# A place for each task in the common order, and no filler matmuls between scores and routing steps

### What does this kernel compute?

```python
q, k, v = x @ Wq.T, x @ Wk.T, x @ Wv.T             # 16 heads of 8
attn = softmax(where(causal, q k^T / sqrt(8), -inf))
x = layernorm(x + (attn @ v) @ Wo.T)
scores = sigmoid(x @ router_w.T)                   # 64 experts in 8 groups
# group score = sum of its two best (scores + bias); 4 groups stay; 8 experts are chosen;
# coef = 2.5 * score / sum of the chosen scores
h = silu(x @ Wg[e]) * (x @ Wu[e]) * coef[:, e]     # for all 64 experts, width 64 each
out = sum_e h @ Wd[e] + silu(x @ SWg) * (x @ SWu) @ SWd
x = layernorm(x + out)
```

### Which lines change?

The formulas of places (one spacing per kind of task, one set for the steady stretch and one for the start) are replaced by tables: for each kind, one place for each of its tasks, in units of an expert unit from the start of the sequence's experts. Sequences 0, 1 and 2 have tables of their own (FIRST, SECOND, THIRD with EXPERTS_FIRST, EXPERTS_SECOND, EXPERTS), 3 to 7 share STEADY, and the last has EXPERTS_LAST. The list is sorted by place as a whole. In the tables the first expert product (g at -3.109) stands behind all 20 routing steps of sequence 0, behind 36 mx and 22 st tasks and one pv of sequence 1, and behind the input load of sequence 2. By the old formulas about 40 mx, 25 st, 2 pv of sequence 1 and the first projections of sequence 2 stood ahead of it. FILL becomes 0 for mx, st and tk; the 8 and the 24 at the start stay. coefT transposes two token tiles at a time, so its result has 128 rows of 256 columns, and its store takes two transfers; the small transpose of the maxima (mT) takes all 128 columns.

```diff
-HEAD = {'mx': (0.1, 0.43, 0.75), 'st': (0.15, 0.222, 0.7), 'mask': 0.82}
...
-STEADY_ARGS = (-55.75, -46.0, 2, -64.5, (-59.15, -52.9, -49.4, -47.4, 0.3), -10.25, 0.27)
...
+FIRST = {
+    "ld": (-62.251,),
+    "q": (-55.073,),
...
+    "x1T": (-14.64,),
+    "router": (-13.977,),
+    "tk": (-13.742, -12.227, -11.661, -11.638, -11.309, -11.207, -11.182, -10.975, -10.32, -10.271, -9.272,
+        -8.993, -8.777, -8.041, -7.991, -7.484, -7.212, -6.557, -6.262, -4.561,),
+    "coefT": (-2.11,),
+    "c": (0.241, 1.761,),
+}
...
+EXPERTS_FIRST = {
+    "g": (-3.109, 0.214, 1.961, 3.004, 4.126, 4.893, 5.607, 7.031, 8.275, 9.27, 10.463, 11.117, 11.711, 13.966,
...
+def places_of(table):
+
+    return [(at, kind, i) for kind, ats in table.items()
+            for i, at in (ats.items() if type(ats) is dict else enumerate(ats))]
+
+
+def order():
+
+    out = [(at, kind, 0, i) for at, kind, i in places_of(WEIGHTS)]
+    for n in range(B):
+        experts = EXPERTS_LAST if n == B - 1 else (EXPERTS_FIRST, EXPERTS_SECOND, EXPERTS)[min(n, 2)]
+        for table in ((FIRST, SECOND, THIRD, STEADY)[min(n, 3)], experts):
+            out += [(n * UNITS + at, kind, n, i) for at, kind, i in places_of(table)]
     return [(kind, n, i) for _, kind, n, i in sorted(out, key=lambda x: x[0])]
...
-FILL = dict(mx=1, st=1, tk=1)
+FILL = dict(mx=0, st=0, tk=0)
 FILL_BEFORE, FILL_START = 8, 24
...
-    ALL = Segment(prologue_order() + order(0, B - 1, range(B)))
+    ALL = Segment(order())
...
-        max_parts = sb("max_parts", [P, MAX_PARTS, HG * NT], BF16)
+        max_parts = sb("max_parts", [P, P // (HG * NT), HG * NT], BF16)
...
-                        sp.dma_start(coef_dram[par], coef_T[:, :]).then_inc(coef_stored, 16)
+                        for t in range(2):
+                            sp.dma_start(coef_dram[par].rearrange("e (k t q) -> t e k q", t=2, q=P)[t],
+                                         coef_T[t * E:(t + 1) * E, :].rearrange("e (k q) -> e k q", q=P))\
+                                .then_inc(coef_stored, 16)
...
-                        for t in range(NT):
-                            mm = pe.transpose(ob[0:E, t * P:(t + 1) * P], chosen[:, t, :], id_sb[:, :])
+                        for tt in range(NT // 2):
+                            mm = pe.transpose(ob[:, tt * P:(tt + 1) * P],
+                                              chosen[:, 2 * tt:2 * tt + 2, :].rearrange("p t e -> p (t e)"), id_sb[:, :])
```

More of the change, by code:

```diff
@@ L118 @@
[L118 to L124, removed]
-STEADY_ARGS = (-55.75, -46.0, 2, -64.5, (-59.15, -52.9, -49.4, -47.4, 0.3), -10.25, 0.27)
-PACKED_ARGS = ((5.5, 10.496, 1.05, -3.25, (2.6, 4.3, 7.839, 10.9, 0.55), 27.773, 0.094), (22.25, 27.5, 1.1, 13.708, (22.25, 24.5, 26.1, 28.35, 0.05), 56.25, 0.22))
-STEADY = attention_places(*STEADY_ARGS, HEAD, GROUP, TAIL)
@@ L131 @@
[L131 to L136, removed]
 def split_down(n, u):
     return u % 2 == 1 and n < B - 1
[L144 to L159, removed]
@@ L162, in order @@
[L162 to L170, removed]
-    return [(kind, n, i) for _, kind, n, i in sorted(out, key=lambda x: x[0])]
[L174 to L182, removed]
@@ L185 @@
-FILL = dict(mx=1, st=1, tk=1)
+FIRST = {
+    "ld": (-62.251,),
+    "q": (-55.073,),
+    "qsplit": (-51.205, -50.706,),
+    "k": (-49.975,),
+    "ksplit": (-49.204, -48.08,),
[14 rows of a table added]
+    "mask": (-40.691, -37.011, -36.486, -36.316, -31.602, -30.905, -30.852, -30.065, -28.052, -27.453, -26.353,
+        -24.965, -20.864, -20.752, -20.116, -20.01,),
+    "pv": (-36.159, -29.859, -24.782, -19.372,),
+    "ot": (-34.39, -26.342, -24.516, -18.692,),
+    "on": (-32.38, -25.354, -19.59, -17.844,),
+    "ldtok": (-32.604,),
+    "attT": (-17.743,),
+    "oproj": (-16.777,),
+    "ln": (-16.752, -15.97, -15.885,),
+    "x1": (-15.574, -15.416, -15.304, -15.219,),
+    "x1T": (-14.64,),
[5 more added lines that the diff above has]
+}
@@ new lines @@
+SECOND = {
+    "ld": (-72.431,),
+    "q": (-71.761,),
+    "qsplit": (-69.767, -69.62,),
+    "k": (-69.341,),
+    "ksplit": (-68.987, -68.461,),
[14 rows of a table added]
+    "mask": (-51.293, -47.529, -46.076, -45.517, -40.832, -35.645, -33.87, -32.974, -24.099, -23.934, -22.722,
+        -22.096, -16.697, -16.691, -15.517, -15.024,),
+    "pv": (-44.902, -32.83, -21.468, -13.176,),
+    "ot": (-42.733, -29.97, -18.4, -11.442,),
+    "on": (-41.026, -24.135, -17.153, -11.43,),
+    "ldtok": (-15.158,),
+    "attT": (-9.71,),
+    "oproj": (-9.318,),
+    "ln": (-9.091, -8.868, -8.802,),
+    "x1": (-8.269, -8.101, -7.735, -7.584,),
+    "x1T": (-6.658,),
+    "router": (-6.093,),
+    "tk": (-5.967, -5.294, -5.088, -4.888, -4.804, -4.613, -4.529, -4.07, -4.024, -3.696, -3.176, -2.903,
+        -2.266, -2.124, -1.994, -1.569, -1.337, -1.043, -0.832, -0.462,),
+    "coefT": (0.602,),
+    "c": (1.97, 3.066,),
+}
@@ new lines @@
+THIRD = {
+    "ld": (-69.126,),
+    "q": (-64.593,),
+    "qsplit": (-64.516, -63.774,),
+    "k": (-63.046,),
+    "ksplit": (-61.851, -59.558,),
[14 rows of a table added]
+    "mask": (-43.8, -40.697, -40.139, -37.962, -35.887, -32.19, -30.751, -30.574, -26.893, -24.812, -23.687,
+        -22.382, -17.542, -15.778, -15.169, -14.246,),
+    "pv": (-37.757, -29.662, -21.453, -13.916,),
+    "ot": (-36.0, -29.022, -19.731, -13.167,),
+    "on": (-35.93, -22.008, -14.259, -12.851,),
+    "ldtok": (-18.927,),
+    "attT": (-9.651,),
+    "oproj": (-9.263,),
+    "ln": (-9.154, -9.13, -8.785,),
+    "x1": (-8.304, -8.217, -8.044, -7.422,),
+    "x1T": (-6.503,),
+    "router": (-5.595,),
+    "tk": (-5.247, -5.101, -4.922, -4.83, -4.399, -4.25, -4.098, -3.968, -3.801, -3.551, -3.218, -3.178, -2.583,
+        -2.255, -1.815, -0.987, -0.612, -0.4, -0.355, -0.348,),
+    "coefT": (0.226,),
+    "c": (0.242, 1.86,),
+}
@@ new lines @@
+STEADY = {
+    "ld": (-85.024,),
+    "q": (-64.276,),
+    "qsplit": (-63.926, -63.598,),
+    "k": (-63.291,),
+    "ksplit": (-63.054, -61.989,),
[14 rows of a table added]
+    "mask": (-42.72, -41.975, -40.138, -38.01, -36.074, -34.179, -31.772, -30.834, -27.264, -25.448, -23.995,
+        -22.349, -18.294, -17.54, -14.875, -13.43,),
+    "pv": (-37.635, -30.07, -21.68, -13.413,),
+    "ot": (-36.709, -28.446, -18.915, -12.538,),
+    "on": (-35.97, -28.113, -14.881, -11.248,),
+    "ldtok": (-9.793,),
+    "attT": (-9.763,),
+    "oproj": (-9.208,),
+    "ln": (-8.993, -8.92, -8.91,),
+    "x1": (-7.888, -7.834, -7.673, -7.492,),
+    "x1T": (-6.527,),
+    "router": (-5.889,),
+    "tk": (-5.622, -5.422, -5.132, -5.055, -4.955, -4.572, -4.277, -4.029, -3.737, -3.562, -3.294, -2.876,
+        -2.764, -2.519, -1.826, -1.664, -1.385, -1.165, -0.833, -0.65,),
+    "coefT": (0.101,),
+    "c": (0.36, 1.513,),
+}
@@ new lines @@
+EXPERTS_FIRST = {
[25 rows of a table added]
+    "fin": (34.99,),
+    "finT": (35.38,),
+    "ln": {3: 35.463, 4: 35.613, 5: 35.942},
+    "finx": (36.69, 36.77, 37.539, 39.396,),
+}
+EXPERTS_SECOND = {
[25 rows of a table added]
+    "fin": (34.722,),
+    "finT": (34.948,),
+    "ln": {3: 35.615, 4: 36.202, 5: 36.84},
+    "finx": (37.71, 37.769, 39.111, 46.946,),
+}
+EXPERTS = {
[25 rows of a table added]
+    "fin": (35.023,),
+    "finT": (35.171,),
+    "ln": {3: 35.23, 4: 35.628, 5: 35.634},
+    "finx": (36.26, 37.209, 37.362, 41.234,),
+}
+EXPERTS_LAST = {
[21 rows of a table added]
+    "fin": (86.494,),
+    "finT": (86.639,),
+    "ln": {3: 89.451, 4: 91.074, 5: 91.399},
+    "finx": (92.632, 93.567, 99.558, 104.396,),
+}
@@ new lines @@
+WEIGHTS = {
+    "wld": (-56.531, -56.384, -47.421, -46.872, -42.585, -41.341, -40.132, -39.275, -25.529,),
+    "chunk": (-49.604, -47.209, -45.46, -44.958, -41.133, -40.296, -35.179, -34.642, -24.091,),
+}
+def places_of(table):
[7 more added lines that the diff above has]
+            out += [(n * UNITS + at, kind, n, i) for at, kind, i in places_of(table)]
+    return [(kind, n, i) for _, kind, n, i in sorted(out, key=lambda x: x[0])]
@@ L280, in build @@
         x1T = sb("x1T", [P, S])
-        coef_T = x1T[0:E, :]
+        coef_T = x1T[:, 0:S // 2]
         th = sb("th", [P, NT, E])
@@ L497, in tasks @@
                         after(sp, seg, ob_free, BANK_O, task)
-                        sp.dma_start(coef_dram[par], coef_T[:, :]).then_inc(coef_stored, 16)
+                        for t in range(2):
+                            sp.dma_start(coef_dram[par].rearrange("e (k t q) -> t e k q", t=2, q=P)[t],
+                                         coef_T[t * E:(t + 1) * E, :].rearrange("e (k q) -> e k q", q=P))\
+                                .then_inc(coef_stored, 16)
                     if kind == "c":
-                        after(sp, seg, coef_stored, ("coefT",), ("coefT", n, 0), 16)
+                        after(sp, seg, coef_stored, ("coefT",), ("coefT", n, 0), 16 * 2)
                         before = ("h", n, 2 * i - 2) if i >= 2 else ("h", n - 1, UNITS - 3 + 2 * i)
@@ L576, in tasks @@
```

(7 more changed lines are left out.)

### What did one profiled run look like?

The page is one execution under the profiler, slowest core; times in us unless marked ns, Lnnn a source line. Parts: engine busy times, 40 slices in busy tenths (PEclk is TensorE's granted clock), DMA queues, the critical chain, the costliest instruction groups (busy, mean ns, idle before and its releaser), DMA issues.

```text
span 992.6 us, 16009 instructions
## 1 busy us (share of the span) xinstructions
PE 944.1 (95%) x4986; PEld 578.9 (58%) x4998; DVE 763.6 (77%) x2373; ACT 453.0 (46%) x866; POOL 601.9 (61%) x651
## 2 busy tenths in 40 slices
PE   5799989999999999999999999999999999999996
PEld 2244556665666655666566655666566656665663
DVE  4665767789967997789967997789967996478665
ACT  3354435454454445454554454554454545533221
POOL 2532127766676657766676657766576657765553
PEclk8799999999999999999999999999999999999999
DMA  8542044322633344332633254432633222332431
GB/s 290 154 153 60 26 133 165 112 95 83 216 98 121 105 152 146 126 97 84 215 98 120 88 167 140 132 98 78 216 104 120 88 94 97 116 129 72 135 118 62
DMA packets 62675, 121.68 MB, mean 123 GB/s; under 512 B 6528, under 2 KB 34048, under 8 KB 62080
## 3 DMA queue, kind: packets, MB, share of 16 engines
q1 hardware_dynamic: 62592, 120.67, 37.7%
HBM read 98.37 MB, written 22.02 MB: 121 GB/s over the span
## 4 chain that ended last, share of the span: by engine, by line
PE 69%; DVE 20%; issue 4%; DMA 3%; ACT 2%; POOL 1%; SPq 0%; POOLq 0%; DVEq 0%
PE acc L659 10%; PE st L589 6%; PE ob L601 6%; PE sm L571 6%; PE pu L530 5%; PE pg L530 5%; PE pu L532 5%; PE pu L531 5%; PE pg L531 4%; PE pg L532 4%; DVE max_out L961 4%; DVE hid L1029 3%; PE acc L526 3%; DVE hid L1020 2%; PE acc L644 2%
## 5 line engine op out<-in xcount | busy, mean ns | idle before, releaser
L773 POOL TENSOR_TENSOR hid<-hid,coef_b 128x512 f32<-128x512 f32 x240 | 308.8, 1287 | 172.6 <-DVE hid L1029 135.6
L961 DVE CUSTOM_DVE_ANT_0 max_out<-sm,causal_sb 128x128 bf16<-128x128 f32 (+3 forms) x512 | 237.3, 485 | 101.1 <-PE sm L571 99.9
L722 ACT ACTIVATE hid<-pg 128x512 f32<-128x512 f32 x243 | 145.2, 597 | 317.1 <-PE pg L532 316.4
L1020 DVE SCALAR_TENSOR_TENSOR hid<-hid,pg 128x512 f32<-128x512 f32 x243 | 166.3, 684 | 73.8 <-ACT hid L722 73.7
L694 ACT ACTIVATE probs<-st 128x512 f32<-128x512 f32 (+1 forms) x384 | 187.4, 526 | 30.2 <-PE st L589 28.3
L777 POOL TENSOR_TENSOR hid_lo<-hid,hid_hi 128x512 fp32r<-128x512 f32 x112 | 143.7, 1283 | 70.1 <-ACT hid_hi L729 68.9
L1029 DVE TENSOR_TENSOR hid<-hid,pu 128x512 f32<-128x512 f32 x235 | 160.3, 682 | 8.7 <-PE pu L532 5.0
L571 PE MATMUL sm<-k_stack,q_stack 72*128 72x128 bf16 (+3 forms) x512 | 137.8, 310 | 14.4 <-DMA k_stack<-k_rows_dram 10.0
L759 POOL TENSOR_SCALAR_AFFINE_SELECT probs<-probs 128x256 f32<-128x256 f32 x256 | 102.0, 422 | 73.7 <-ACT probs L694 73.2
L530 PE MATMUL pg<-x_hi,wg_hi 128*128 128x512 f32 x240 | 140.7, 586 | 1.5 <-DVE hid L1020 1.3
L659 PE MATMUL acc<-hid,wd_sb 128*128 128x512 f32 x246 | 125.8, 592 | 0.4 <-DVE hid L1038 0.4
(11 more groups left out here) (160 smaller groups left out, 1326.8 us busy)
## 6 DMA issues: line engine op xcount, KB each, us to landing
coef_b<-coef_dram SPq DMA_DIRECT2D x128, 512.0 KB, 3.9
q_rows_dram<-qk_parts SPq DMA_DIRECT2D x24, 384.0 KB, 3.3
k_rows_dram<-qk_parts SPq DMA_DIRECT2D x24, 384.0 KB, 3.6
q_stack<-q_rows_dram SPq DMA_DIRECT2D x64, 144.0 KB
k_stack<-k_rows_dram SPq DMA_DIRECT2D x64, 144.0 KB
xT_sb<-in_xT SPq DMA_DIRECT2D x8, 256.0 KB, 4.0
y<-in_x SPq DMA_DIRECT2D x8, 256.0 KB, 4.2
out<-out_sb SPq DMA_DIRECT2D x8, 256.0 KB, 2.7
```

Source lines behind the costliest of these rows:

```text
L722: act.activation(hid_of(n, i), gate_bank(n, i)[:, :], ACT.Tanh, scale=0.5).then_inc(tanh_done, 1)
L773: pool.tensor_tensor(hid_of(n, i), hid_of(n, i), coef_b[:, half % 2, j, :], ALU.mult)\
L961: last = dve.tensor_tensor_reduce(out=max_out[:, seg.nth(BANK_SM, task) % 2, col:col + wide], in0=sm_of(seg, task)[:, col:col + wide], in1 ...
L1020: dve.scalar_tensor_tensor(hid_of(n, i), hid_of(n, i), 1.0, gate_bank(n, i)[:, :], ALU.add, ALU.mult).then_inc(a_done, 1)
```

### How fast was the old version?

| What | us |
| --- | --- |
| median of three runs | 992.98 |
| the profiled execution, its own time | 994.74 |
| its span | 992.6 |
| TensorE matmul busy | 944.1 (95%) |
| VectorE busy | 763.6 (77%) |
| ScalarE busy | 453.0 (46%) |
| GpSimd busy | 601.9 (61%) |
| filler products, total | 73.2 |
| filler products in 0 to 25, 25 to 50, 50 to 75 us | 10.35, 14.33, 12.07 |
| filler products in 75 to 100, 100 to 125, 125 to 150 us | 15.42, 15.50, 5.54 |
| mean granted TensorE clock | 0.987 of 2.4 GHz |

### What was predicted before the run?

The prediction took TensorE as full with filler ahead of the first expert product, mostly covering slack, and 98 per cent busy in the steady stretch. Sum: 993 - 15 + 4 + 3 - 2 = 983 us, range 966 to 999.

### What happened to the run time?

Run time went down by 2.5%.

The kernel takes 968.7 us (median of four, 965.66 to 970.28) against 993.0 us before: a ratio of 0.975, 95% interval 0.9722 to 0.9778, 24.3 us less. The profiled execution took 967.46 us with a span of 965.7 us, 26.9 us less than the span before.

The account below looks back on a forecast made before the run.

Parts of the forecast that it names:

- Filler out of the start gives 15 us: Ahead of the first expert product: at most about 21 us of filler can leave the path, 15 us counted as gain.
- The clock takes 4 us back: In the start: without filler the clock sits between 1.2 and 2.4 GHz, mostly hidden by VectorE's pace; 4 us lost.
- Tasks moved behind the first expert product cost 3 us net: Second and third sequences' attention left for the steady stretch, TensorE 98 per cent busy, is paid in full: 3 us net.
- Two transposes of the coefficients for four gain 2 us: In coefT: two transposes for four at 0.47 us save 0.24 us eight times, 2 us gained.
- The steady order has under 2 per cent of idle to gain, and nothing was put there: In the steady stretch: the order itself has under 2 per cent of idle to gain, put at nothing.
- The strongest way to a slower time, 1005 us by scattered places,: Start no shorter at lower clock; TensorE waits for VectorE, 1.5 per cent more of 850 us: 1005 us; slower overall 0.21.

### Why was the prediction right in direction and wrong in reason and size?

The prediction said faster, 983 us, 10 us of gain. It was 24.3 us (ratio 0.975, 0.9722 to 0.9778). Two terms failed, each by about 14 us or more: the gain from taking the filler out, put at 15 us, and the new order behind the first expert product, put at nothing.

**The main cause of the measured outcome is the order of the tasks, not the filler.** With the new order and the old filler the kernel took 964.2 us (ratio 0.9699); with the filler taken out of the old order it took 992.1 us (0.9984, interval up to 1.0001). Laid out by the runs: two transposes for four in coefT, with the wide transpose of the maxima, 993.6 to 990.3 us; the new order behind the first expert product to 976.4; fewer tasks ahead of that product to 972.9, a step not clear of noise; the new order among those tasks to 964.2; the filler out, back up to 968.7. So the order is worth 26.1 us (990.3 to 964.2), 13.9 of them behind the first expert product.

- *Filler out of the start gives 15 us.* Wrong, and the term that carried the forecast. It was read from the filler's share of the chain of waits up to 150 us, 25 us. A share of the chain is not what leaves it: taken out of the old order alone, the filler gave 1.5 us, not told from nothing, and taken out of the new order it cost 4.5 us. The filler stood in waits that remained without it.
- *The clock takes 4 us back.* Right in kind; no run shows its price by itself. Without filler the granted clock in 50 to 75 us was 0.77 and not 1.00, and a group of 32 probability-times-value matmuls took 4.0 to 4.5 us, not 2.3. In the new order that outweighed the room won: first expert product at 125.0 us without filler, 121.4 with it, and 968.7 against 964.2 us in all. The two were not timed side by side; their intervals against the kernel before (0.9722 to 0.9778, 0.9678 to 0.972) just do not meet. TensorE: Matmul & The Clock Gate of the Trainium skill (Part 1) has the clock at 1.2 GHz when TensorE has been idle and at 2.4 GHz when it has been busy; the trace agrees: in 12.5 to 25 us the matmuls of the kernel after cover 4.0 us of 12.5 and the clock is at 0.50 in the 25 us behind, and from 150 to 900 us, where they cover over 97 per cent of every stretch, it is at 1.00.
- *Tasks moved behind the first expert product cost 3 us net.* No such cost was seen. They moved that product 6.8 us earlier (136.3 to 129.5) and cost 3.9 us in the next sequence; the time fell by 3.5 us, which is not clear of noise. Each score task in the start carries a filler matmul and stands in front of the product; behind it it has none. It was also wrong that the third sequence's projections stood ahead of the product before: they stood behind it in both orders. What really moved was, of the second sequence, four score parts for the maximum and four for the probabilities, three masks, two steps and a transpose of the maxima, a load of a stack and a product of probabilities and values; and of the first the transposed coefficients and their first two broadcasts.
- *The inner order of the start* had no term. With the same tasks ahead of the first expert product, their new order took the kernel from 972.9 to 964.2 us: 8.7 us.
- *Two transposes of the coefficients for four gain 2 us.* Right within the noise: 3.3 us measured (0.15 to 0.43 per cent, so 1.5 to 4.3 us), together with the wider transpose of the maxima, which no run separates from it.
- *The steady order has under 2 per cent of idle to gain, and nothing was put there.* Wrong by 14 us: with the old start kept, the new order behind it took the kernel from 990.3 to 976.4 us, and the profiles place 12.3 of these 13.9 us behind the first expert product. The share was read rightly and not priced. TensorE was idle for 15 of the 840 us from 142 to 982 us, 1.8 per cent, and that is more than the whole gain forecast; the kernel after is idle for 4.7 of the 825 us from 130 to 955. Three middle sequences took 328.6 us in place of 336.9, with 0.6 us of idle time in place of 5.5. The largest of these waits was the up product's, for a bank that a multiply on VectorE frees: 5.5 us before, 1.4 after. VectorE's idle time in front of that multiply rose from 8.7 to 40.7 us. Perfetto Trace Analysis of the Trainium skill (Identifying the Most-Contended Engine) warns that matmul busy share is no good measure of how close TensorE is to its limit; the trace agrees in a small part, as 3.4 of the 8.3 us by which the three sequences got shorter had been booked as busy.
- *The strongest way to a slower time, 1005 us by scattered places,* did not come, because the places fit each other. It was a real risk all the same: with only the expert tasks put back on their regular places among the new ones of attention the kernel took 1061.6 us.

What stays open is by which waits the order within the start gains; no run separates them. Which half of the tables makes the steady gain is open too.

### What carries over to other kernels?

Don't price filler by its share of the critical chain: see what the engine would do in its place, and what clock it would do it at. Here 170 filler matmuls, 64 us of TensorE time, cost nothing that could be told from noise in the old order and were worth 4.5 us in the new one.

Price a small share of idle time in microseconds before it is put at nothing: 1.8 per cent of a long steady stretch was 15 us here, and a search of places won most of it. Read a long matmul record against the end of the one before it, not against its twin: a record of 0.80 us beside one of 0.41 lost nothing, and one of 0.50 us ended 0.84 us after the one before it. Places belong together; half of a tuned set can be far worse than none of it.

### What did the hardware show that was not expected?

The old order took 992.1 us without its filler at a mean granted clock of 0.955 to 0.961, and 993.6 us with it at 0.983 to 0.988: the lower clock in the start cost nothing there that could be told from noise. And a move of places alone, every instruction otherwise the same, moved the time between 964.2 and 1061.6 us, with transfers that had been hidden (k_stack) becoming a wait of 24.8 us in 520.
